# Graph attention mixture of experts: a quarter of the gated sum moved to TensorE and ScalarE, reloads and carry rearranged

### What is the reference?

```python
# x: 6250 x 256 after the first layer, xn = layernorm(x)
e = leaky_relu(a_src[src] + a_dst[dst])            # edges sorted by dst in the kernel
alpha = softmax of e over the edges of one dst
agg = segment_sum(h[src] * alpha, dst) + b_gat
scores = layernorm(agg).reshape(M, HEADS, 4).mean(heads)
w = softmax(top2(scores))                          # g[:, e] is w or 0
out = x + xn's experts:
for e in range(4):
    out += g[:, e, None] * (gelu(xn @ W1[e] + b1[e]) @ W2[e] + b2[e])
```

### What was edited?

Five things change.

- **Experts and exponentials.** ScalarE takes three chunks' exponentials in every two blocks of experts to the end (before: two in each block from block 8 on).
- **Reloads.** ScalarE's queue, not SyncE's, reloads `x_all` and the first four slots of `y`, right after the experts and before the remaining chunks.
- **Unneeded chunks.** TensorE, not VectorE, counts `rec_st` up for the chunks that aren't needed, by a matmul of one element each.
- **Carry.** It is scattered after the gather of tile 8 instead of 12, and read back in two parts (16 tiles, 33 tiles).
- **Combination.** Of each four slots VectorE combines three. For the fourth ScalarE makes, per tile, four 128x128 diagonals of a gate, TensorE sums `ident @ x` and the four `diag @ y` in PSUM, and ScalarE copies the sum back and stores the slot. The loops over slots are unrolled, and SyncE stores VectorE's slots.

```diff
-AHEAD = 4
+CARRY_AT = 8
@@ SyncE
-            sp.wait_ge(dn_mm, NMB * NE * QB)
-            sp.dma_start(x_all, x2_tab.rearrange("(t p) d -> p t d", p=P)).then_inc(fx_in, 16)
+            for part, ts in enumerate(NODE_PARTS):
+                sp.wait_ge(c_scat, 16)
+                sp.dma_start(node_c[:, ts, :], carry_tab[ts.start * P:ts.stop * P, :].rearrange("(t p) c -> p t c", p=P)
+                             ).then_inc(c_in[part], 16)
...
+            for i in range(YL):
+                for s in (0, 1, 3, 2):
+                    if s == YS - 1:
+                        sp.wait_ge(cb_mm, YT * (i + 1))
+                    else:
+                        sp.wait_ge(fo_rdy, (YS - 1) * i + s + 1)
+                        store_out((YS * i + s) * YT, YT, P)
+                    if i < YL - 1:
+                        load_y((YS * (i + 1) + s) * YT, YT, s)
+                    elif s == 0:
+                        load_y(YL * YS * YT, 1, 0)
@@ GpSimd
-                if t == NT // 4:
+                if t == CARRY_AT:
@@ ScalarE
-            with act.Fori(1, AHEAD) as i:
+            with act.Fori(1, NMB // 2 - 1) as i:
                 two_blocks(i)
...
+            act.wait_ge(dn_mm, NMB * NE * QB)
+            act.dma_start(x_all, x2_tab.rearrange("(t p) d -> p t d", p=P)).then_inc(fx_in, 16)
+            act.wait_ge(y_st, 16 * NMB)
+            for s in range(YS):
+                act.dma_start(y_in[s].rearrange("p t e d -> p t (e d)"),
+                              y_tab[s * YT * P:(s + 1) * YT * P, :].rearrange("(t p) n -> p t n", p=P)).then_inc(fy_in[s], 16)
...
+                for e in range(NE):
+                    op = nc.scalar.activation(diag[:, n % 2, e, :], ident[:, :], ACT.Identity, scale=gates[:, t, e:e + 1])
+                op.then_inc(diag_rdy, 1)
...
+                nc.scalar.activation(x_all[:, t, :], ps[:, n % 4, 0:D], ACT.Copy).then_inc(cb_ev, 1)
@@ TensorE
+            with pe.Fori(0, NCH // 2) as i:
+                for s in range(2):
+                    with pe.If(chunks > 2 * i + s):
+                        pe.wait_ge(sc_done, 2 * i + s + 1)
+                    with pe.If(chunks <= 2 * i + s):
+                        nc.tensor.matmul(ps[0:1, 7, 0:1], ones[0:1, 0:1], ones[0:1, 0:1], start=True, stop=True
+                                         ).then_inc(rec_st[s], 16)
             pe.wait_ge(last_rdy, 1)
...
+            for n in range(YL * YT):
...
+                nc.tensor.matmul(ps[:, n % 4, 0:D], ident[:, :], x_all[:, t, :], start=True, stop=False)
+                pe.wait_ge(diag_rdy, n + 1)
+                for e in range(NE):
+                    mm = nc.tensor.matmul(ps[:, n % 4, 0:D], diag[:, n % 2, e, :], y_in[YS - 1][:, n % YT, e, :],
+                                          start=False, stop=(e == NE - 1))
+                mm.then_inc(cb_mm, 1)
@@ VectorE
-                    with dve.If(chunks <= 2 * i + s):
-                        V.tensor_copy(z1[:, bass.ds(2 * i + s, 1), 0], zeros[:, 0:1]).then_inc(rec_st[s], 16)
...
-            dve.wait_ge(c_in, 16)
+                dve.wait_ge(c_in[part], 16)
                 dve.wait_ge(r_in[part], 16 * NN)
...
+            for i in range(YL):
+                if i < 2:
+                    node_gates(i)
+                for s in range(YS - 1):
+                    combine((YS * i + s) * YT, YT, s, i)
+            combine(YL * YS * YT, 1, 0, YL)
```

More of the change, by code:

```diff
@@ L174, in gnn_ffn @@
         assert at + NT * CR <= 2 * NP + P
+        diag = carve(big_h, HEADS * FC + 4 * CH * RW, 2 * NE * P).rearrange("p (s e n) -> p s e n", s=2, e=NE)
         y_in = [carve(big_t, i * YT * NE * D, YT * NE * D) for i in range(3)] + [ring[:, :]]
@@ L305, in gnn_ffn @@
         b2_rdy = sem("b2_rdy")
-        c_rdy, c_scat, c_in, nd_q, nd_act = sem("c_rdy"), sem("c_scat"), sem("c_in"), sem("nd_q"), sem("nd_act")
+        c_rdy, c_scat, nd_q, nd_act = sem("c_rdy"), sem("c_scat"), sem("nd_q"), sem("nd_act")
+        c_in = [sem(f"c_in{i}") for i in range(2)]
         fy_in = [sem(f"fy_in{i}") for i in range(YS)]
         fx_in, fo_rdy, fo_out = sem("fx_in"), sem("fo_rdy"), sem("fo_out")
+        gates_rdy, diag_rdy, cb_mm, cb_ev = sem("gates_rdy"), sem("diag_rdy"), sem("cb_mm"), sem("cb_ev")
         scrap = sb("scrap", [P, 5])
@@ L439, in load_y, with store_out @@
                              y_tab[bass.ds(t * P, n * P), :].rearrange("(t p) n -> p t n", p=P)).then_inc(fy_in[s], 16)
[L441 to L455, removed]
+            def store_out(t, tiles, rows):
+                sp.dma_start(out[t * P:t * P + (tiles - 1) * P + rows, :].rearrange("(t p) d -> p t d", p=rows),
+                             x_all[0:rows, t:t + tiles, :]).then_inc(fo_out, 16)
+            for i in range(YL):
[9 more added lines that the diff above has]
+                        load_y(YL * YS * YT, 1, 0)
+            sp.wait_ge(fo_rdy, (YS - 1) * YL + 1)
+            store_out(YL * YS * YT, 1, N - (NT - 1) * P)
             sp.wait_ge(fo_out, 16 * (YL * YS + 1))
@@ L704, in _ @@
             two_blocks(0)
-            with act.Fori(1, AHEAD) as i:
+            with act.Fori(1, NMB // 2 - 1) as i:
                 two_blocks(i)
[L708 to L711, removed]
+            experts(NMB - 2, {2: 3 * NMB // 2 - 3}, False)
+            experts(NMB - 1, {1: 3 * NMB // 2 - 2, 3: 3 * NMB // 2 - 1}, True)
+            act.wait_ge(dn_mm, NMB * NE * QB)
[4 more added lines that the diff above has]
+                              y_tab[s * YT * P:(s + 1) * YT * P, :].rearrange("(t p) n -> p t n", p=P)).then_inc(fy_in[s], 16)
+            with act.Fori(3 * NMB // 2, NCH) as c:
                 with act.If(chunks > c):
@@ L715, in _, with gate_diagonals, keep_combined, combine_slot @@
             nc.scalar.activation(rowt[0:20, 5:7, :], rowt[0:20, 5:7, :], ACT.Exp).then_inc(row_ex, 1)
[L716 to L720, removed]
+            def gate_diagonals(n):
+                after(act, cb_mm, n - 1)
+                t = (YS * (n // YT) + YS - 1) * YT + n % YT
+                for e in range(NE):
+                    op = nc.scalar.activation(diag[:, n % 2, e, :], ident[:, :], ACT.Identity, scale=gates[:, t, e:e + 1])
+                op.then_inc(diag_rdy, 1)
+            def keep_combined(n):
+                act.wait_ge(cb_mm, n + 1)
+                t = (YS * (n // YT) + YS - 1) * YT + n % YT
+                nc.scalar.activation(x_all[:, t, :], ps[:, n % 4, 0:D], ACT.Copy).then_inc(cb_ev, 1)
+            def combine_slot(i):
+                act.wait_ge(gates_rdy, min(i, 1) + 1)
+                for k in range(YT + 1):
+                    if k < YT:
+                        gate_diagonals(YT * i + k)
+                    if k:
+                        keep_combined(YT * i + k - 1)
+                t = (YS * i + YS - 1) * YT
+                act.wait_ge(cb_ev, YT * (i + 1))
+                act.dma_start(out[t * P:(t + YT) * P, :].rearrange("(t p) d -> p t d", p=P), x_all[:, t:t + YT, :]
+                              ).then_inc(fo_out, 16)
             for n, ts in enumerate(NODE_PARTS):
@@ L729, in _ @@
                 if n == 0:
[L730 to L734, removed]
+                    combine_slot(0)
+            for i in range(1, YL):
+                combine_slot(i)
         @block.tensor
@@ L981, in _ @@
             pe.wait_ge(y_ev, 2 * NMB * NE)
+            chunks = pe.value_load(row_i[0:1, 0:1], min_val=2, max_val=NCH)
+            with pe.Fori(0, NCH // 2) as i:
[5 more added lines that the diff above has]
+                                         ).then_inc(rec_st[s], 16)
             pe.wait_ge(last_rdy, 1)
@@ L989, in _ @@
             mm.then_inc(back_tp, 1)
+            pe.wait_ge(fx_in, 16)
+            for n in range(YL * YT):
+                if n % YT == 0:
+                    pe.wait_ge(fy_in[YS - 1], 16 * (n // YT + 1))
+                t = (YS * (n // YT) + YS - 1) * YT + n % YT
+                after(pe, cb_ev, n - 3)
+                nc.tensor.matmul(ps[:, n % 4, 0:D], ident[:, :], x_all[:, t, :], start=True, stop=False)
[4 more added lines that the diff above has]
+                mm.then_inc(cb_mm, 1)
         @block.vector
@@ L1611, in node_gates, with combine @@
                 step(V.reciprocal(nt(7)[:, :, 2], top))
-                step(V.tensor_tensor(gates[:, ts, :], nt(2), bc(nt(7)[:, :, 2].unsqueeze(2), [P, NN, NE]), ALU.mult))
-            def combine(t, n, s, i, steps):
+                V.tensor_tensor(gates[:, ts, :], nt(2), bc(nt(7)[:, :, 2].unsqueeze(2), [P, NN, NE]), ALU.mult
+                                ).then_inc(gates_rdy, 1)
+                dve.wait_ge(gates_rdy, part + 1)
+            def combine(t, n, s, i):
                 dve.wait_ge(fy_in[s], 16 * (i + 1))
                 for e in range(NE):
[L1618 to L1623, removed]
+                    ops = [V.scalar_tensor_tensor(out=x_all[:, t + k, :], in0=y_in[s][:, k, e, :], scalar=gates[:, t + k, e:e + 1],
```

(5 more changed lines are left out.)

### What did one profiled run look like?

The page is one execution under the profiler, slowest core; times in us unless marked ns, Lnnn a source line. Parts: engine busy times, 40 slices in busy tenths (PEclk is TensorE's granted clock), DMA queues, the critical chain, the costliest instruction groups (busy, mean ns, idle before and its releaser), DMA issues.

```text
span 2430.2 us, 23609 instructions
## 1 busy us (share of the span) xinstructions
PE 1519.5 (63%) x6750; PEld 1091.1 (45%) x6750; DVE 1188.1 (49%) x3519; ACT 357.4 (15%) x573; POOL 1672.0 (69%) x1750
## 2 busy tenths in 40 slices
PE   3665555665444455533789999999768787865000
PEld 2454444554444445533655566656435454543000
DVE  8476657676679898842752121212121212121498
ACT  2200000000000000000343232323122222221000
POOL 1477777777777777777477777777777777777520
PEclk8766666656556666655889999999979898987555
DMA  8131111111122222111442222222212221222856
GB/s 219 58 99 51 53 53 50 53 51 52 53 61 56 54 55 62 53 52 50 92 138 47 53 47 53 50 50 53 47 23 47 53 46 23 47 53 47 244 207 218
DMA packets 144584, 174.50 MB, mean 72 GB/s; under 512 B 61232, under 2 KB 113468, under 8 KB 144375
## 3 DMA queue, kind: packets, MB, share of 16 engines
q0 software_dynamic: 55424, 65.19, 12.6%
q1 hardware_dynamic: 76139, 76.27, 10.0%
q10 hardware_dynamic: 12940, 32.09, 3.9%
HBM read 114.64 MB, written 59.31 MB: 72 GB/s over the span
## 4 chain that ended last, share of the span: by engine, by line
POOL 66%; issue 23%; DVE 6%; PE 2%; SPq 1%; DMA 1%; DVEq 0%; ACT 0%; POOLq 0%; ACTq 0%
POOL ring L482 33%; POOL big_h L523 31%; DVE big_x L1622 3%; POOL adst_edge L513 2%; PE ps L772 1%; SPq L334 1%; PE ps L916 1%; POOL big_h L543 1%; PE ps L762 0%; DVE st L1045 0%; DMA big_h<-carry_tab 0%; DVE big_t L1081 0%; DVEq L1622 0%; DMA carry_tab<-big_h,carry_idx 0%; DVE ring L1072 0%
## 5 line engine op out<-in xcount | busy, mean ns | idle before, releaser
L482 POOL DMA_INDIRECT ring<-hp_tab,g_cols x832 | 794.5, 955 | 270.6 <-issue 265.7
L523 POOL DMA_INDIRECT big_h<-src_tab,s_src x800 | 765.3, 957 | 243.8 <-issue 243.8
L846 PE MATMUL ps<-ring 128*128 128x128 f32 x1664 | 377.7, 419 | 492.9 <-issue 379.9
L846 PEld LDWEIGHTS ps<-ring 128*128 128x128 f32 x1664 | 352.3, 322 | 510.7 <-issue 472.8
L951 PE MATMUL ps<-big_t,big_x 128*128 (+1 forms) x896 | 382.9, 585 | 135.7 <-ACT big_x L671 126.5
L963 PE MATMUL ps<-big_x 128*112 128x256 f32 x1792 | 440.5, 389 | 10.2 <-ACT big_x L671 10.2
L1454 DVE TENSOR_TENSOR big_h<-big_h 128x128 f32<-128x128 f32 x25 | 8.0, 321 | 791.3 <-DMA big_h<-src_tab,s_src 791.3
L963 PEld LDWEIGHTS ps<-big_x 128*112 128x112 f32 x1792 | 304.5, 177 | 104.2 <-issue 21.1
L951 PEld LDWEIGHTS ps<-big_t,big_x 128*128 128x128 f32 x896 | 179.5, 206 | 307.3 <-issue 229.8
L1135 DVE TENSOR_SCALAR ring<-iota_row,g_cols 128x128 f32<-128x128 f32 x832 | 224.0, 367 | 1.6 <-issue 1.0
L671 ACT ACTIVATE big_x<-ps,b1m 128x448 f32<-128x448 f32 x224 | 134.1, 634 | 126.7 <-PE ps L951 126.4
(11 more groups left out here) (297 smaller groups left out, 1192.8 us busy)
## 6 DMA issues: line engine op xcount, KB each, us to landing
y_tab<-ring ACTq DMA_DIRECT2D x14, 1792.0 KB, 7.6
big_t<-y_tab SPq DMA_DIRECT2D x9, 2048.0 KB, 10.3
ring<-hp_tab,g_cols POOLq DMA_INDIRECT x832
big_h<-src_tab,s_src POOLq DMA_INDIRECT x800
rec_tab<-big_h SPq DMA_DIRECT2D x25, 384.0 KB
big_x<-x SPq DMA_DIRECT2D x7, 896.0 KB, 11.8
big_x<-x_tab SPq DMA_DIRECT2D x1, 6272.0 KB, 21.5
ring<-y_tab SPq DMA_DIRECT2D x3, 2048.0 KB, 10.3
```

The costliest lines, as they stand in the source:

```text
L482: pool.indirect_dma_start(out=g_ring[:, g % 2, j, :], out_offset=None, in_=hp_tab, in_offset=bass.IndirectOffsetOnAxis(ap=srcT[:, g, j:j + ...
L523: pool.indirect_dma_start(out=rec_in[:, s, j, :], out_offset=None, in_=src_tab, in_offset=bass.IndirectOffsetOnAxis(ap=s_src[:, c * CH + j ...
L846: mm = nc.tensor.matmul(ps[:, s, 0:P], g_ring[:, s, j, :], oh_ring[:, s, j, :], start=(j == 0), stop=(j == ET - 1))
```

### How fast was the old version?

| What | Value |
|---|---|
| three executions | 2432.12, 2427.84, 2433.59 us, median 2432.12 |
| profiled execution, its span | 2432.0 us, 2430.2 us |
| POOL busy | 1672.0 us (69%) |
| PE busy | 1519.5 us (63%) |
| DVE busy | 1188.1 us (49%) |
| ACT busy | 357.4 us (15%) |
| chain that ended last | POOL 66%, issue 23%, DVE 6%, PE 2%, SPq 1%, DMA 1% |
| expert matmul 128x256 f32 (L963), mean | 389 ns |
| exponentials of chunk 0 (L665) start | 1291.65 us |
| exponentials of the last chunk (L665) start | 2256.04 us |
| last store of y_tab (L693) issued | 2231.6 us |

### What was predicted before the run?

GpSimd's gathers set the pace until about 2267 us, and its last gather then holds the second gates. From 2432.1 us, 10 for the second gates and 16 for the combination were subtracted: 2406 us, range 2397 to 2417.

### What happened to the run time?

Run time went down by 0.65%.

The kernel after takes 2415.82 us (median of 4 executions, 2414.22 to 2417.03) beside 2430.38 us for the kernel before on the same chip (2427.84 to 2433.59). The ratio is 0.9935, with a 95% interval of 0.9921 to 0.9948. That is 14.6 us less by the medians, where 26 us had been forecast. The profiled execution took 2414.22 us and has a span of 2412.5 us; it is 1.6 us faster than its median, and the profiled execution of before (2432.0 us) is 1.6 us slower than its own, so the two spans differ by 17.7 us.

What follows compares the result with a forecast made beforehand.

Steps and rivals of the forecast that it cites:

- the start of the second gates: In the tail: GpSimd's last gather sets it, at about 2332 instead of 2342.01, a gain of 10 us.
- the gathers and the experts ahead of the tail: Until about 2267 us: GpSimd's gathers set the pace unchanged, experts end some 130 us earlier; given 0 us.
- the counting of unneeded chunks: At the tail's start: TensorE's loop has the same branches VectorE's had; no more than 1 us either way.
- the first gates: In the tail: they wait for the 16th gather instead of the carry and start at 2290 instead of 2297.70.
- the combination behind the second gates: At the end: six slots at 6.7 us instead of eight at 7.04 each, a gain of 16 us.
- what the diagonals cost: TensorE and ScalarE in the combination: about 3 us a tile, 12 a slot, hidden; last slot ends near 2400.

Runs made afterwards that it cites:

- the five of changed kernels: One trace each of the kernel after and its variants: VectorE combining all slots, carry and reloads as before, reloads after the gathers, fourth slot's last reload cut; 2411.16 to 2422.47 us.

### Why was the prediction right in its direction and too high in its gain?

The forecast was 2406 us, a gain of 26; measured were 2415.8, a gain of 14.6 by the medians and 17.7 us in the two profiled spans (2430.2 to 2412.5). The main cause of the gain: TensorE and ScalarE take two of the eight slots that VectorE combined after the second gates (the split). With VectorE combining all slots again and the rest of the change kept, the stretch from the start of the second gates to the end took 84.99 us instead of 74.75, and the kernel 2422.5 us. In the spans the 17.7 us are 10.2 of this, 3.2 that the rest of the change took from the same stretch, and 5.7 from an earlier start of the second gates, less 1.4 by which the first node gather came later. The 8.3 us between 26 and 17.7 lie in two terms of the forecast: 5.7 in the start of the second gates and 2.6 in the combination behind them.

**Right: the gathers and the experts ahead of the tail.** With 60.00 of 60 us busy, TensorE at its full clock just keeps pace with GpSimd's gathers, so three chunks' exponentials in each two blocks could go on to the end. The experts were through near 2090, their last store 132 us earlier than before (about 130 forecast), and GpSimd's busy share didn't change (45.5 of 60 us). From its first gather for the chunks to its last, GpSimd took 1007.9 us before and 1008.2 after.

**Right: the counting of unneeded chunks.** It was put at no more than 1 us either way. From the last chunk's scan to the first node gather it took 14.25 us with VectorE counting and 14.19 with TensorE.

**Right: the first gates.** Forecast at 2290, waiting for the 16th gather; measured 2291.64, waiting for a gather. But next to the split this lead is worth nothing that stands clear of the noise. With the carry and the reloads put back as they were, the first gates came 7.7 us later after the first gather and the second gates only 0.3 us, and the kernel took 2413.0 us (ratio to before 0.9924, the whole change 0.9935, intervals overlapping).

**Mis-sized: the start of the second gates.** The term was "second gates at about 2332 instead of 2342.01, a gain of 10 us". They started at 2337.75, a gain of 4.3. That GpSimd's last gather would be what they wait for was right: VectorE stood idle 8.33 us for it. Its landing was put too early. The first gather was 1.4 us later than in the trace of before; the gathers took 62.8 us to issue, where the sum used the 62.2 of before (their pace is 1.25 us, but 1.3 beside the combination, which now starts earlier); and the last one landed 5.8 us after its issue, where the sum left 2. This last term is the largest miss, 3.7 of the 5.7 us. The trace of before already shows node gathers that took 4.7 to 6.1 us to land beside SyncE's reloads. An experiment isolated the late landing: with SyncE's reloads and stores held until the gathers had landed, the last one landed within 2.4 us, the second gates started 3.35 us sooner after the first gather, and the kernel took 2411.5 us. The forecast had taken the bulk loads away from the first gates but counted none beside the last gathers, though the slots set off reloads there. The page "DMA: Bandwidth & Descriptors" of the Trainium skill (section "Queues, rings and completion order") says that each DMA engine takes turns between the queues that have work, a whole packet at a time; by that rule a small gather waits for packets of the bulk queue. This agrees with a landing of 5.8 us beside the reloads and stores and 2.4 without, but no run shows by which step the gather is held up.

**Why two parts of the change count only once.** In the kernel before, VectorE's own work set the start of the second gates, 74.36 us after the first gather. With a slot taken off VectorE but the carry and the reloads as before it was 68.99, with the earlier carry and reloads but VectorE combining all slots 68.82, and with both 68.67, since in all three GpSimd's last gather holds it. The forecast's sum had this floor in it, only 6 us too low.

**Mis-sized: the combination behind the second gates.** Six slots at 6.7 us instead of eight at 7.04 were to bring 16 us. The slots took 6.73, but the stretch from the second gates to the end shrank by 13.4 us (88.19 to 74.75). 2.4 us went to a wait for the reload of VectorE's last slot, and 0.6 us more passed behind its last operation. From 2370 to 2400 us the DMA engines were full (share 1.01) at 379 GB/s. By an estimate from the sizes, four slots and their stores (10.5 MB) in the 20.2 us that VectorE needs for its three ask for about 520 GB/s; so the three engines empty the buffers faster than they are refilled. With three of the four tiles (1.5 MB) of the fourth slot's reload, which goes just ahead of this one, left out, the wait was gone and the stretch took 71.61 us. With VectorE combining all slots there was no such wait either, at 367 GB/s and a share of 1.00 in the same 30 us. The forecast saw a late reload only for TensorE's slot and gave VectorE's none.

**Right in its sum, by luck in its parts: what the diagonals cost.** A slot on TensorE and ScalarE was put at 12 us, four tiles of 3 us, and took 12.05. But its first tile took 5.15 us, with eight matmuls in 3.78 us at a granted clock of 0.52, and the three behind it about 2.2 us each, with eight matmuls in 1.89 us at 1.00. The reload for its last slot was issued at 2378.17 and not at 2371, as SyncE issues it behind the store of VectorE's second slot (2376.32), and that slot ended at 2404.79 instead of near 2400. This is still before VectorE's end at 2407.57.

**What stays open.** The first node gather came at 2267.65 in the one trace of before, at 2269.08 in that of after, and at 2266.89 to 2271.79 in the five of changed kernels. A spread as large is there before any changed code runs: the first gather for the chunks started at 1243.1 before, 1244.2 after, and 1239.8 to 1246.1 in the five. From there to the last of these gathers it took 1007.9 us before and 1008.0 to 1010.7 in the five. So the 1.4 us are not shown to come from the change, with a single trace of each kernel. Open too is what makes VectorE's slots 6.7 us instead of 7.04: before, 0.15 us of idle time stands between many groups of its operations, and with the loops unrolled it is gone, but no run undid the unrolling alone.

### What carries over to other kernels?

Before adding up gains along one engine, list what else each later wait needs, and put a time on it: two improvements that both end at the same third event are paid once. Work that finishes earlier sets off its transfers earlier; ask what small, urgent transfers are in flight then, and hold the bulk ones back if they have slack. When an engine is given help with consuming buffers, check whether the refill at the measured rate still keeps up.

### What did the runs show of the hardware?

Small gathers of 128 short rows landed 2.2 to 2.4 us after their issue with quiet DMA queues. Beside 2 MB loads the last four of the kernel after took 5.4 to 5.8 us and the slowest 7.3, and those of the kernel before had a median of 5.8. The pace of their issue stayed the same (62.84 us from the first to the last with the loads held back, 62.78 without). The loads of `y` with the stores of the output ran at 379 GB/s over 30 us with a DMA share of 1.01. That 379 lies under the 435 GB/s that the page "DMA: Bandwidth & Descriptors" of the Trainium skill (section "Where 436 GB/s comes from") gives as the ceiling. The same section says that between HBM and SBUF the HBM side binds, at about 358 GB/s; the 379 measured here, with one core running, lies above that. The eight matmul records of four 128x256 float32 products took 3.78 us at a granted clock of about 0.5 and 1.89 us at 1.00.
